# Three bias tables laid as rows, late constants loaded behind the first tokens, and absolute sums moved from blocks 0 to 7 into blocks 1 to 7

## The edit

The three bias tables (L0_attn_bg, L0_ffn_b1, L1_ffn_b1) are laid out on the host as one row per partition, so that each is loaded in 128 rows (32 or 128 bytes) where it was gathered in single values of 4 bytes. Ahead of phase 1 only the identity and bg are loaded and waited for; the other seven loads are issued behind the first two loads of tokens, and their first users wait for a semaphore of their own. The sums of absolute values are taken ten a block, at the steps 0, 1, 2, 4, 6, 8, 9, 10, 12 and 14 of the blocks 1 to 6, and the last four at the steps 0, 1, 2 and 4 of block 7.

```diff
+    elif LAID.get(k) == "column":
+        w = w.reshape(-1, P).T
...
-        sp.dma_start(K.ident[:], cd["c_ident"].ap()).then_inc(S.c_ld, 16)
-        sp.dma_start(K.mask[:], cd["c_mask"].ap()).then_inc(S.c_ld, 16)
-        sp.dma_start(K.blk[:], cd["c_blk"].ap()).then_inc(S.c_ld, 16)
-        sp.dma_start(K.ones[:], cd["c_ones"].ap()).then_inc(S.c_ld, 16)
-        sp.dma_start(K.onesb[:], cd["c_onesb"].ap()).then_inc(S.c_ld, 16)
-        sp.dma_start(K.nbg[:], K.W["L0_attn_bg"].ap().rearrange(
-            "(i p) -> p i", p=P)).then_inc(S.c_ld, 16)
-        sp.dma_start(K.b1c0[:], K.W["L0_ffn_b1"].ap().rearrange(
-            "(i p) -> p i", p=P)).then_inc(S.c_ld, 16)
-        sp.dma_start(K.identf[:], cd["c_identf"].ap()).then_inc(S.c_ld, 16)
-        sp.dma_start(K.b1c1[:], K.W["L1_ffn_b1"].ap().rearrange(
-            "(i p) -> p i", p=P)).then_inc(S.c_ld, 16)
-    K.n_c = 9 * 16
+    sp = nc.sync
+    sp.dma_start(K.ident[:], cd["c_ident"].ap()).then_inc(S.c_ld, 16)
+    sp.dma_start(K.nbg[:], K.W["L0_attn_bg"].ap()).then_inc(S.c_ld, 16)
+    S.c_rdy, S.c_x = sem("c_rdy"), sem("c_rest")
...
-    K.ve.wait_ge(S.c_ld, K.n_c)
+    K.ve.wait_ge(S.c_ld, 32)
...
 PREP1 = (0, 2, 4, 6, 8, 11, 12, 15)
+PREPA = (0, 1, 2, 4, 6, 8, 9, 10, 12, 14)
...
             if it == 8 and g == 0:
+                pe.wait_ge(S.c_x, 16 * 7)
                 prep_scale_pe(K, 0)
...
-            if 0 <= it < 8 and g % 2 == 0:
-                prep_abs(K, 0, 8 * it + g // 2)
+            if 1 <= it < 8 and g in PREPA and 10 * (it - 1) + PREPA.index(g) < 64:
+                prep_abs(K, 0, 10 * (it - 1) + PREPA.index(g))
...
+            if it == 1 and g == 0:
+                ve.wait_ge(S.c_x, 16 * 7)
             if it >= 1:
                 p1_ve_chunk(K, it - 1, g // 8, g % 8)
...
+    def load_rest():
+        for dst, name in ((K.mask, "c_mask"), (K.blk, "c_blk"), (K.ones, "c_ones"), (K.onesb, "c_onesb"),
+                          (K.identf, "c_identf")):
+            s.dma_start(dst[:], K.cd[name].ap()).then_inc(S.c_x, 16)
+        s.dma_start(K.b1c0[:], K.W["L0_ffn_b1"].ap()).then_inc(S.c_x, 16)
+        s.dma_start(K.b1c1[:], K.W["L1_ffn_b1"].ap()).then_inc(S.c_x, 16)
...
+        if it == -1:
+            load_rest()
```

More of the change, by code:

```diff
@@ L41 @@
 LAID = {"L0_ffn_W1": "rows", "L1_ffn_W1": "rows", "L0_ffn_W2": "cols", "L1_ffn_W2": "cols",
-        "L1_attn_Wk": "rows", "L1_attn_Wv": "rows", "L1_attn_Wq": "rows", "L1_attn_Wo": "rows"}
+        "L1_attn_Wk": "rows", "L1_attn_Wv": "rows", "L1_attn_Wq": "rows", "L1_attn_Wo": "rows",
+        "L0_attn_bg": "column", "L0_ffn_b1": "column", "L1_ffn_b1": "column"}
 ATTN1 = ("L1_attn_Wk", "L1_attn_Wv", "L1_attn_Wq", "L1_attn_Wo")
@@ L107, in lay_out @@
         w = w.T.reshape(w.shape[1] // P, P, D)
+    elif LAID.get(k) == "column":
+        w = w.reshape(-1, P).T
     return np.ascontiguousarray(w)
 def dev_shape(k, s):
+    if LAID.get(k) == "column":
+        return [P, s[0] // P]
     return [max(s) // P, P, D] if k in LAID else s
@@ L206, in emit_all @@
     K.stg_base = [0] * 4
-    with nc.allow_non_contiguous_dma(reason="one-time small bias loads"):
-        sp = nc.sync
-        sp.dma_start(K.ident[:], cd["c_ident"].ap()).then_inc(S.c_ld, 16)
-        sp.dma_start(K.mask[:], cd["c_mask"].ap()).then_inc(S.c_ld, 16)
-        sp.dma_start(K.blk[:], cd["c_blk"].ap()).then_inc(S.c_ld, 16)
-        sp.dma_start(K.ones[:], cd["c_ones"].ap()).then_inc(S.c_ld, 16)
-        sp.dma_start(K.onesb[:], cd["c_onesb"].ap()).then_inc(S.c_ld, 16)
-        sp.dma_start(K.nbg[:], K.W["L0_attn_bg"].ap().rearrange(
-            "(i p) -> p i", p=P)).then_inc(S.c_ld, 16)
-        sp.dma_start(K.b1c0[:], K.W["L0_ffn_b1"].ap().rearrange(
-            "(i p) -> p i", p=P)).then_inc(S.c_ld, 16)
-        sp.dma_start(K.identf[:], cd["c_identf"].ap()).then_inc(S.c_ld, 16)
-        sp.dma_start(K.b1c1[:], K.W["L1_ffn_b1"].ap().rearrange(
-            "(i p) -> p i", p=P)).then_inc(S.c_ld, 16)
-    K.n_c = 9 * 16
+    sp = nc.sync
+    sp.dma_start(K.ident[:], cd["c_ident"].ap()).then_inc(S.c_ld, 16)
+    sp.dma_start(K.nbg[:], K.W["L0_attn_bg"].ap()).then_inc(S.c_ld, 16)
+    S.c_rdy, S.c_x = sem("c_rdy"), sem("c_rest")
     K.spreads = {}
-    S.c_rdy = sem("c_rdy")
-    K.ve.wait_ge(S.c_ld, K.n_c)
+    K.cd = cd
+    K.ve.wait_ge(S.c_ld, 32)
     nc.vector.memset(K.epsc[:], LN_EPS)
@@ L938, in p2_se @@
     se, S, a = K.se, K.S, K.nc.scalar
+    se.wait_ge(S.c_x, 16 * 7)
     for n in range(NF + 1):
```

## The program it belongs to

```python
xn = _layernorm(x, axis=-1)
G = jax.nn.sigmoid((xn @ Wg + bg))             # bg: 1024 values, L0_attn_bg
...
scale = jnp.maximum(jnp.mean(jnp.abs(w)), 1e-08)   # of W1 and W2, 4096x1024 each
w_t = jnp.clip(jnp.round(w / scale), -1.0, 1.0)
h = jnp.einsum('bsd,fd->bsf', x, _ternary(W1)) + b1   # b1: 4096 values
...
x = x + attention0(xn) + ffn0(xn)
x = x + attention1(_layernorm(x)) + ffn1(_layernorm(x))  # ffn1 has a b1 of its own
```

## The kernel as it stood

| what | value |
|---|---|
| three runs | 4387.67, 4801.43, 4887.63 us |
| profiled execution, time of the slowest core | 4383.61 us |
| its span | 4382.4 us |
| spans of the cores | 4363.2 to 4382.4 us |
| PE / DVE / ACT / POOL busy | 91% / 54% / 45% / 7% |
| PE busy by tenths, first two of 40 slices | 2, 9 |
| DMA busy by tenths, first two slices | 8, 5 |

### One profiled run, no edit

One profiled execution on the slowest core, in us unless ns is written; L12 is line 12 of the kernel. 1 busy time (PEld: TensorE's weight loads), 2 busy tenths in 40 slices (PEclk: granted clock), 3 DMA queues, 4 the chain that ended last, 5 costly groups with the idle time before them and its releaser, 6 DMA issues.

```text
span 4382.4 us, 71891 instructions; the slowest of 8 cores (4363.2 to 4382.4 us)
## 1 busy us (share of the span) xinstructions
PE 3996.5 (91%) x27246; PEld 1966.7 (45%) x27246; DVE 2385.0 (54%) x3175; ACT 1966.4 (45%) x2483; POOL 315.2 (7%) x457
## 2 busy tenths in 40 slices
PE   2988888799999999968999999999998789999999
PEld 1777667544444444433333333333333334444444
DVE  1566788512232554464565564465454487777774
ACT  1766444234333122205878876677884222222220
POOL 0101111111000110010000000000000101101110
PEclk9999789799999999979999999999999899999999
DMA  8544444485454444351000011210003501111111
GB/s 143 158 144 145 145 143 140 121 232 137 130 142 133 158 149 126 117 183 41 11 13 10 9 34 43 89 44 7 6 1 94 171 20 44 49 49 39 49 39 58
DMA packets 160646, 390.82 MB, mean 89 GB/s; under 512 B 24372, under 2 KB 41012, under 8 KB 159798
## 3 DMA queue, kind: packets, MB, share of 16 engines
q1 hardware_dynamic: 111078, 216.33, 15.8%
q0 software_dynamic: 49232, 169.90, 14.4%
HBM read 304.38 MB, written 109.05 MB: 94 GB/s over the span
## 4 chain that ended last, share of the span: by engine, by line
PE 80%; DVE 7%; DVEq 4%; DMA 3%; issue 2%; SPq 2%; ACT 1%; ACTq 0%
PE ps L909 10%; PE ps L867 9%; PE ps L1571 9%; PE ps L1615 9%; PE ps L462 8%; PE ps L1249 8%; PE ps L1227 7%; PE ps L1253 5%; PE ps L1282 5%; PE ps L902 3%; PE ps L1289 2%; DVE OD L1382 2%; DMA s_x<-xh_ 2%; PE ps L1303 2%; DVEq L707 1%
## 5 line engine op out<-in xcount | busy, mean ns | idle before, releaser
L1322 ACT ACTIVATE Pr_<-ps 128x1024 bf16<-128x1024 f32 x1024 | 1030.8, 1026 | 332.9 <-PE ps L1227 318.1
L867 PE MATMUL ps<-xnB,w1f 128*128 128x512 bf16 x2048 | 457.0, 381 | 24.9 <-DMA w1f<-s_w1t 17.3
L1634 ACT ACTIVATE hT<-z,b1c 128x512 bf16<-128x512 f32 x256 | 184.4, 722 | 631.9 <-DVE z L1674 631.8
L1249 PE MATMUL ps<-Pr_,vk 128*64 128x512 bf16 x2048 | 416.1, 402 | 49.1 <-DVE OD L1382 49.0
L1571 PE MATMUL ps<-q,u 128*128 128x512 bf16 x2048 | 449.4, 381 | 9.7 <-DVE z L1674 9.7
L1615 PE MATMUL ps<-u,hT 128*128 128x512 fp8e4 x2048 | 448.7, 380 | 0.0
L909 PE MATMUL ps<-w2f,hT 128*128 128x512 fp8e4 x2048 | 447.2, 379 | 0.0
L945 ACT ACTIVATE hT<-ps,b1c 128x512 bf16<-128x512 f32 x256 | 175.3, 687 | 560.0 <-PE ps L867 556.1
L1227 PE MATMUL ps<-qT_,kT_ 64*128 64x512 bf16 x2048 | 399.2, 386 | 2.0 <-ACT Pr_ L1322 1.0
L1253 PE MATMUL ps<-Pr_,onesb 128*64 128x512 bf16 x2048 | 393.1, 379 | 0.0
L1571 PEld LDWEIGHTS ps<-q,u 128*128 128x128 fp8e4 x2048 | 199.6, 98 | 259.3 <-issue 26.4
(11 more groups left out here) (176 smaller groups left out, 5311.5 us busy)
## 6 DMA issues: line engine op xcount, KB each, us to landing
wna<-L_ffn_W POOLq DMA_DIRECT2D x128, 512.0 KB, 4.4
wnb<-L_ffn_W POOLq DMA_DIRECT2D x128, 512.0 KB, 6.8
xt<-x_in SPq DMA_DIRECT2D x16, 1024.0 KB, 8.3
xr<-x_in SPq DMA_DIRECT2D x32, 512.0 KB, 4.5
s_x<-xr SPq DMA_DIRECT2D x32, 512.0 KB, 4.4
xh_<-s_x SPq DMA_DIRECT2D x64, 256.0 KB, 3.1
s_x<-xh_ SPq DMA_DIRECT2D x64, 256.0 KB, 3.3
x<-s_x SPq DMA_DIRECT2D x32, 512.0 KB, 4.1
```

The lines of the kernel that those rows point to most:

```text
L867: mm = t.matmul(o, K.w1f[:, ft * D + j * P:ft * D + (j + 1) * P], xb[:, :, j, :], start=j == 0, stop=j == 7)
L1249: t.matmul(bank(K, 4)[par * 64:par * 64 + 64, :], p3_vk(K, u, kt, par), pr[:, par * 512:(par + 1) * 512], start=kt == 0, stop=kt == 15, sk ...
L1322: a.activation(K.Pr[i % NP][:], bank(K, 2 * (i % 2), 2), AF.Exp, bias=-14.0, scale=0.125).then_inc(S.a_ex, 1)
```

## On the chip

Run time went down by 0.74%.

The changed kernel took 4345.05 to 4355.83 us in its undisturbed runs, the kernel before 4376.24 to 4387.67 us in the same session; the ratio is 0.9926, with a 95% interval of 0.9906 to 0.9947. That is 0.74%, or about 32 us, where 41 us were forecast (4384 to 4343 us). Executions that a lower granted clock on the cores of a die made longer (4453 to 4967 us here) are left out of every comparison. The profiled execution took 4353.32 us.

The account below looks back on a forecast made before the run. It took the loads, with SyncE held by single-value tables, to bound the kernel's start. From 4384 us, less 48 us at block 0's end, plus 7 us for the sums, it forecast 4343 us, 4318 to 4374 in 8 of 10 cases.

Parts of the forecast that it names:

- The mechanism: Kernel start: SyncE, held 54.01 us issuing single-value table loads, delays the first tokens to 61.10 us; row tables allow issue within about 2 us.
- the cost of the sums: ScalarE, block heads: step 1's sum adds about 1.2 us in seven blocks, step 9's perhaps half in six; together +5 to 10.
- the gain booked for the end of block 0: End of block 0: 48 us gained, from a start 55 us earlier with a probable further wait for wk or wq.
- a first projection near 30 us: Start of block 0: tokens land at 10 to 18 us, first matmul possible at 21 to 29, wg at about 28.
- The tables, not the weights: Kernel start: tables of single values set it, since wg needed only 18.8 us and wq 56.6 us from issue.
- block 0 wait again, for wk or wq: Block 0: probably waits again for wk or wq, which were first used 22 and 30 us into it.
- wq at about 66 us: Weight loads at the start: tokens delay wg to about 28 us and wq to about 66 us.
- the first 2 MB of tokens: DMA engines at the start: 2 MB of tokens delay the weights by half of their 12.6 us spacing and a little more.
- the 2 to 3 us that block 0 was to give back without its sums: Block 0 on ScalarE: without its sums it gives back some 2 to 3 us, hidden under its waits.
- The other side: Blocks 1 to 7: sums outrun three weight buffers, or low clock lasts longer; 8 us a block, 4400 us; no own chance.

## Review

### Why the prediction came out as it did

The kernel got faster by 0.74%, where 0.9% had been forecast. The mechanism and the cost of the sums were right; the step that failed is the gain booked for the end of block 0, 48 us, where 36.6 were measured.

- **Right: the tables of single values held the start.** Before, SyncE spent 54.01 us in issuing the load behind the first table of 4096 single values; with rows the same issue takes 0.59 us, and layer norm starts at 10.73 instead of 74.49 us. The forecast was a first projection near 30 us; it came at 27.87. The order of the loads adds nothing to that: with the tables as rows and the sums moved, but all constants loaded ahead of the tokens, the ratio to the kernel before was 0.9932, against 0.9926 for the whole change, inside each other's intervals. "The tables, not the weights", as the forecast had it, was too simple all the same: a second table of the same size, issued at 60.61 us, as the last projection weight landed, held SyncE for 7.14 us. The first was slow beside the weights. Whether single values issued behind the tokens would have done as well as rows was not run.

- **The step that failed: 48 us of gain at the end of block 0; it was 36.6 us** (at one small activation of ScalarE in the head of block 1, from 140.61 to 104.02 us). This is the main cause of the measured outcome: the early start does not end with the tokens but with the last of the four projection weights, which are loaded in the order wg, wv, wk, wq.

  The forecast had block 0 wait again, for wk or wq, and put wq at about 66 us, with the first 2 MB of tokens as the only delay. TensorE's first matmul with wq came at 77.55 us; the 11.5 us between are the 11.4 us that the gain fell short. Two things are in them. The 56.6 us that wq had needed before counted from its issue at 4.39 us, so it had landed at 61.0 us, and about 6 us for the tokens make 67 already. And until wq landed, the queue of tokens and stores moved 5.53 MB and not 2: block 0's normed tokens were stored and the tokens of the next blocks loaded beside the weights. Beside 5.33 MB more than before, wq took 16.1 us longer from issue to landing, and beside 4.05 MB more (in the run with the constants first) 12.1 us: 3.0 us for each MB in both. By that estimate 2 MB would have cost 6 us. That the traffic is what delays the weights rests on these traces; no run changes it alone.

  TensorE waited 9.23 us for wv, which the forecast did not expect, 3.16 us for wk and 8.53 us for wq. That these waits made block 0 long is shown: with the three weights left out, the same start led to block 1 20.8 us earlier and to 4322 to 4324 us, where the kernel before took about 4376; and with the constants first and the first projection 16 us later, at 44.29 us, block 1 came no later at all (99.52 against 104.02 us). Starting before the weights can follow was worth nothing.

- **Right in size: the sums of absolute values, moved on ScalarE, give back 5 to 10 us.** From block 1 to block 7, six periods took 262.5 us instead of 256.8, so 5.8 us. With the sums moved and the old start kept they took 262.5 us as well, so the sums are the cause. The head of block 1 fits it: step 1's sum now stands between two gate activations like the others, where before only steps 0 and 2 had one there. ScalarE, core 4 of the changed kernel:

```profile
90.35 1.04 ACT L301 ACTIVATE wna<-wna 128x1024 f32<-128x1024 f32 x1
...
91.39 0.82 ACT L586 ACTIVATE spg<-ps,nbg 128x256 f32<-128x256 f32 x2
...
94.51 1.04 ACT L301 ACTIVATE wna<-wna 128x1024 f32<-128x1024 f32 x1
...
95.55 0.82 ACT L586 ACTIVATE spg<-ps,nbg 128x256 f32<-128x256 f32 x2
```

- **Not weighed: what the moved sums are for.** The forecast booked them as a cost only. With the early start and the sums left in blocks 0 to 7, ScalarE stood 39.55 us in block 0, waiting for a weight tile that is queued behind the four projection weights, and block 1 came 19 us later than in the changed kernel (123.18 against 104.02 us). In time the ratio was 0.9956 against 0.9926, with overlapping intervals. Likewise the 2 to 3 us that block 0 was to give back without its sums did not come: with the old start its end stayed where it was, within a microsecond.

- **The other side did not come about.** The three weight buffers kept up: the denser sums cost about 1 us a block, not the 8 that this side supposed. In the blocks behind 8 one die shows a lower granted clock in the kernel before (core 1: 0.76 in 440:560) and the other die in the changed one (core 4: 0.78); the marks above are of cores with 0.91 and 0.93 there.

The sum by measured terms: 36.6 us gained at block 1, less 5.8 us for six periods, leaves 30.8; at the head of block 8 30.5 us were measured, and 29.0 at phase 2; the times say 32 us.

### What to carry to other kernels

A start-up wait hides the next one: before booking a saved wait, list when each later input lands, and count the traffic that the earlier start itself brings into the same DMA engines. Here 57 us at the first matmul were 37 us a block later, because wq's arrival had become the bound. An engine that works in the order of its program must not meet side work on late data ahead of the main chain: moving the sums a block later brought block 1 forward by 19 us, for 5.8 us of cost. And loads of single values are best kept out of the time in which large loads run.

### What the runs showed of the hardware

A load of 4096 single values hardly loaded the DMA engines, but held its issuer, and for how long depended on what ran beside it. In the kernel before, the first such table stood beside the weights: between 6.6 and 60.5 us its queue and the weights' moved 4215 and 4251 packets, 0.09 and 8.92 MB, and SyncE's next issue took 54.01 us. The second, issued at 60.61 us as the last projection weight landed, held the next issue for 7.14 us. From issue to landing they took 60.3 and 8.5 us; the row gives least, median and most of the two (kernel before, core 1, tile b1c, 0:90):

```profile
DMA to landing us min/median/max: 8.5/34.4/60.3
```

TensorE's granted clock fell in or right behind the short waits for weights, and the first matmuls after each wait ran slower. Stretches of core 4 of the changed kernel: PE, PEld, DVE, ACT and POOL busy, then the granted clock, DMA share and GB/s.

```profile
27.87:30.00 2.13, 2.13 (x11) 1.52 (x12) 0.00 (x0) 0.00 (x0) 0.00 (x0) 1.00 1.16 212
30.00:32.00 2.00, 2.00 (x11) 1.45 (x10) 0.00 (x0) 0.46 (x2) 0.00 (x0) 1.00 1.09 241
...
37.40:46.50 9.10, 0.00 (x0) 0.00 (x0) 4.96 (x12) 8.27 (x15) 0.00 (x0) 0.62 1.06 183
46.50:51.80 5.30, 5.22 (x36) 4.14 (x37) 0.69 (x1) 0.00 (x0) 0.00 (x0) 0.69 1.06 168
52.00:55.50 3.50, 3.50 (x36) 3.15 (x34) 1.92 (x3) 0.00 (x0) 0.00 (x0) 1.00 1.10 164
```

In the wait for wv the granted clock was 0.62 on average, and 0.69 while the next 32 matmuls ran, which took 5.18 us; the 32 after them, at the full 2.4 GHz, took 3.66 us. Behind the waits for wk and wq the clock was 0.67 and 0.70, and 32 matmuls took 5.32 and 5.06 us. So three waits cost about 4.6 us beyond themselves. The granted clock does not tell all of it: wg's first 22 matmuls, after 7.55 us of waiting, took 4.1 us, 188 ns each against 114, and the rows give a clock of 1.00 there. What slowed them stays open. In the run with one weight, which had no such waits behind wg, the clock read 1.00 through block 0.
